# A graph attention's logits, segment maxima and sum put into one pass, on one core

**Trace summary.** One profiled execution on the slowest core, in us unless ns is written; L12 is line 12 of the kernel. 1 busy time (PEld: TensorE's weight loads), 2 busy tenths in 40 slices (PEclk: granted clock), 3 DMA queues, 4 the chain that ended last, 5 costly groups with the idle time before them and its releaser, 6 DMA issues. The chain is left out here.

```text
span 5744.1 us, 84912 instructions
## 1 busy us (share of the span) xinstructions
PE 4507.0 (78%) x23463; PEld 3518.0 (61%) x23464; DVE 3166.8 (55%) x8580; ACT 1771.2 (31%) x4408; POOL 3176.6 (55%) x2964
## 2 busy tenths in 40 slices
PE   3878568699986888899978789377377888688788
PEld 2778546577744665568667656255364777577655
DVE  5656567534246887331342389598636555455464
ACT  1000068233315777110013344276131222122231
POOL 1777777678756776000022367675345777677610
PEclk8555589799998999999979855599598999899988
DMA  3999756200027777458556556597265888688700
GB/s 107 330 341 327 234 169 211 54 1 1 1 67 215 236 236 228 147 180 275 179 186 192 164 176 213 181 338 280 83 212 160 261 265 259 197 265 263 242 28 28
DMA packets 661989, 1081.95 MB, mean 188 GB/s; under 512 B 98289, under 2 KB 451962, under 8 KB 661526
## 3 DMA queue, kind: packets, MB, share of 16 engines
q1 hardware_dynamic: 347958, 519.32, 28.9%
q0 software_dynamic: 136576, 358.73, 20.9%
q10 hardware_dynamic: 177120, 199.91, 9.7%
HBM read 767.22 MB, written 309.95 MB: 188 GB/s over the span
## 5 line engine op out<-in xcount | busy, mean ns | idle before, releaser
L2918 POOL DMA_INDIRECT max_rows<-tab,src_r x784 | 741.4, 946 | 282.1 <-issue 228.2
L404 POOL DMA_INDIRECT counts<-put_n,put_at x400 | 565.4, 1414 | 201.8 <-issue 134.8
L2960 PE MATMUL ps_t<-ident,max_rows 128*128 128x128 f32 x3136 | 426.9, 293 | 145.7 <-DMA max_rows<-tab,src_r 145.1
L3015 DVE TENSOR_TENSOR_SCAN run<-same,run,ps_t 128x256 f32<-128x256 bf16 x392 | 271.5, 734 | 467.6 <-PE ps_t L2960 467.6
L2960 PEld LDWEIGHTS ps_t<-ident,max_rows 128*128 128x128 f32 x3136 | 395.5, 205 | 173.9 <-DMA max_rows<-tab,src_r 173.6
L1094 POOL DMA_INDIRECT pair_rows<-tab_kv,src_a x416 | 400.3, 962 | 176.6 <-issue 117.0
L1365 POOL DMA_INDIRECT late_rows<-tab,src_a x416 | 414.6, 997 | 146.2 <-issue 118.5
L748 POOL DMA_INDIRECT logit_rows<-tab,src_a x416 | 419.6, 1009 | 126.6 <-issue 114.7
L1880 PE MATMUL ps_a<-side,blocks 128*128 128x512 f32 x1950 | 460.3, 392 | 0.8 <-PE ps_a L1880 0.6
L2995 ACT ACTIVATE back<-ps_b 128x512 f32<-128x512 f32 x392 | 212.8, 594 | 804.3 <-PE ps_b L2972 804.3
L1880 PEld LDWEIGHTS ps_a<-side,blocks 128*128 128x128 f32 x1950 | 366.1, 188 | 83.1 <-issue 3.1
(11 more groups left out here) (539 smaller groups left out, 10384.4 us busy)
## 6 DMA issues: line engine op xcount, KB each, us to landing
blocks<-counts SPq DMA_DIRECT2D x390, 320.0 KB
seg_rows<-back ACTq DMA_DIRECT2D x196, 512.0 KB, 5.0
slot_rows<-logit_rows ACTq DMA_DIRECT2D x104, 512.0 KB
edge_rows<-slot_rows SPq DMA_DIRECT2D x104, 512.0 KB
slot_rows<-late_rows SPq DMA_DIRECT2D x104, 512.0 KB
sum_rows<-slot_rows SPq DMA_DIRECT2D x104, 512.0 KB
counts<-zeros ACTq DMA_DIRECT2D x130, 320.0 KB
wf<-in_L_ffn_W SPq DMA_DIRECT2D x57, 512.0 KB
```

What stands on the lines that cost most here:

```text
L404: nc.gpsimd.indirect_dma_start(out=g.counts, out_offset=bass.IndirectOffsetOnAxis(ap=g.put_at[:, j:j + 1], axis=0), in_=g.put_n[:, j:j + 1 ...
L2918: nc.gpsimd.indirect_dma_start(out=rows[:, b * Q + j, :], out_offset=None, in_=table, in_offset=bass.IndirectOffsetOnAxis(ap=g.src_r[:, n ...
L2960: ins = t.matmul(ps_t[:, n % R, h, at:at + P], rows[:, b * Q + 2 * h + j, c * P:(c + 1) * P], g.ident[:], start=False, stop=c == KD - 1 an ...
L3015: v.tensor_tensor_scan(run[:, b, c, 0:HG], same[:, b, 0:HG], ps_t[:, n % R, 0, c * HG:(c + 1) * HG], run[:, (b - 1) % Q, c, GP - 1:GP], AL ...
```

**Starting point.**

- median of three runs: 5746.16 us (5743.18 to 5751.95)
- profiled execution: 5745.89 us, span 5744.1 us
- TensorE (PE) busy: 4507.0 us (78%)
- VectorE (DVE) busy: 3166.8 us (55%)
- GpSimd (POOL) busy: 3176.6 us (55%)
- ScalarE (ACT) busy: 1771.2 us (31%)
- DMA: 1081.95 MB, mean 188 GB/s

**Task.**

```
ft = (norm(x) @ W_fc) in 8 heads of 32
e  = leaky_relu(eh[src] + ee + et[dst], 0.2)    # eh, et: per head sums of ft with attn_h, attn_t; ee from edge_attr
ex = exp(e - segment_max(e, dst)[dst])
x += segment_sum(ft[src] * ex / segment_sum(ex, dst)[dst], dst) + bias
x += sum over 8 dense experts (two hidden layers, relu) weighted by a softmax
```

**Change tried.**

`edge_attend` takes the place of `edge_logits`, `segment_max`, `bulk` and `edge_sum` in the first layer. GpSimd gathers each group's rows into a ring of twelve groups, and they stay in SBUF until VectorE has multiplied them. A chunk's logits are summed in PSUM turned, so that each of 16 steps x 8 heads is a partition; the chunk's maxima are scanned there, carried on from a running maximum, and earlier sums are rescaled by a factor for the one tile that a chunk may share with the one before. The selection matrices both come from ScalarE, the product of features and weights runs on VectorE, and zero fills are spread over ScalarE's loop. Sums lag seven groups behind. The flags of steps that no boundary breaks go through DRAM once (`flag_steps`) and are loaded a chunk at a time (`line`).

`Columns` replaces `pair_work`: two accumulating comparisons a column, one with all earlier columns, one with the rest of its block of 40. 120 columns are done in the attention, ten a step; 280 in `experts`, two behind each add. `put_counts` waits for the list of a block, and for the columns 40 before in parts of ten, instead of for all. The puts are split 0, 38, 344, 400 over the stages instead of 0, 24, 54, 360, 400. `moe_x` moves from `slot_rows` to `counts`.

```diff
-PUT0, PUT1, PUT2 = 24, 54, 360
+PUT1, PUT2 = 38, 344
+COUNTED = 3 * BK
+PUTS, PART = 4, BK // 4
@@ put_counts
-        if j and j % BK == 0:
-            pool.wait_ge(g.put, 16 * j)
+        if j == lo or j % BK == 0:
+            pool.wait_ge(g.listed, j // BK + 1)
+        part = j // PART
+        if j % PART == 0 and part >= PUTS:
+            pool.wait_ge(g.put[part % PUTS], 16 * PART * (part // PUTS))
@@ Columns
+    def tally(self, dve, j):
...
+        dve.wait_ge(self.tallied, max(o.at - 2, 0))
+        o.then(v.tensor_scalar(self.equal[:, at, 0:j + 1], place[:, 0:j + 1], place[:, j:j + 1], 0.0, ALU.is_equal, ALU.add,
+                               accum_out=g.put_n[:, j:j + 1]))
+        if j + 1 < EC:
+            o.then(v.tensor_scalar(self.near[:, at, 0:end - j - 1], place[:, j + 1:end], place[:, j:j + 1], 0.0, ALU.is_equal, ALU.add,
+                                   accum_out=self.later[:, j % BK:j % BK + 1]))
@@ edge_attend, GpSimd
+                for n in range(NG):
+                    if n >= R:
+                        pool.wait_ge(weighed, n - R + 1)
+                    for j in range(Q):
+                        nc.gpsimd.indirect_dma_start(
...
@@ edge_attend, SP
+                for n in range(Q):
+                    load(n)
+                for side in range(2):
+                    of = g.cut_slots[side:side + SLOTS].rearrange("(c r l) -> r c l", r=CS, l=P)
+                    for r in range(CS):
+                        sp.dma_start(cuts[r * H:(r + 1) * H, side, :, :], of[r].partition_broadcast(H)).then_inc(cuts_in, 16)
@@ edge_attend, ScalarE
+                for i in range(NG + LAG):
+                    m = i - LAG
+                    if i + 2 < NG:
+                        pick(i + 2)
+                    if 0 <= m + 2 < NG:
+                        measure(m + 2)
+                    if 0 <= m + 1 < NG:
+                        choose(m + 1)
+                    if i % Q == 2:
+                        if 0 < i // Q <= NCH:
+                            exponents(i // Q - 1)
+                        if i < NG:
+                            bring(i // Q)
+                    if i % Q == 3 and i < NG:
+                        scale(i // Q)
+                    if 0 <= m + 1 < NG:
+                        widen(m + 1)
+                    if i < NG:
+                        for k in range(i * FILLS // NG, (i + 1) * FILLS // NG):
+                            fill(k)
@@ edge_attend, VectorE
+                    for j in range(Q):
+                        k = (m - 1) * Q + j
+                        if 0 <= k < STEPS:
+                            add(k, tiles[0][j])
+                        if j == 0 and 0 <= m < NG:
+                            weigh(m)
+                        if r == 2 and j == 1 and 0 < c <= NCH:
+                            lower(c - 1)
+                        if j == 2 and i + 2 < NG:
+                            slot_in(i + 2)
+                    if r == 3 and 0 < c <= NCH:
+                        rescale(c - 1, tiles[1][0])
+                    if r == 3 and c < NCH:
+                        leak(c)
+                        peak(c, 0)
+                        peak(c, 1)
+                    elif r == 0 and 0 < c <= NCH:
+                        carry(c - 1)
+                        give(c - 1)
+                    elif r == 1 and 0 < c <= NCH:
+                        settle(c - 1, 0)
+                        settle(c - 1, 1)
+                    for left in range(left, min(left + 10, COUNTED)):
+                        columns.tally(dve, left)
+                    left = min(left + 1, COUNTED)
@@ edge_attend, TensorE
+                def total(m, j):
...
+                    t.matmul(ps_a[:, k % 4, 0:C], sel[:, m % 2, j, :], msg[:, m % 2, j, :], start=True, stop=True).then_inc(summed, 1)
@@ experts, VectorE
                         ins.then_inc(added, 1)
+                        for left in range(left, min(left + 2, EC)):
+                            columns.tally(dve, left)
+                        left = min(left + 1, EC)
@@ gnn0
-        edge_logits(nc, g, g.tab8, D + 8, et, logits, 0, D, attr_w=wee[:], pairs=True)
...
-        edge_sum(nc, g, None, tail.acc, weights, heads=8)
+        edge_attend(nc, g, g.tab8, et, wide, tail.acc)
```

More of the change, by code:

```diff
@@ L771, in _ @@
             def _(pool):
[L772 to L782 removed]
+                columns.dumps()
@@ new lines, in _ @@
+                for n in range(Q):
[4 more added lines that the diff above has]
+                        sp.dma_start(cuts[r * H:(r + 1) * H, side, :, :], of[r].partition_broadcast(H)).then_inc(cuts_in, 16)
+                flags = g.flag_steps.rearrange("(s c r) -> s c r", s=2, r=CS)
+                sp.wait_ge(flagged, 2)
+                with nc.allow_non_contiguous_dma("one number a step"):
+                    for side in range(2):
+                        sp.dma_start(flags[side].rearrange("c r -> r c"), through[0:P:H, side, :]).then_inc(flags_out, 16)
@@ new lines, in _ @@
+                v.tensor_scalar(minus[:], g.pidx[:], -1.0, None, ALU.mult).then_inc(ready, 1)
+                v.memset(slid[:], 0.0).then_inc(blank, 1)
+                dve.wait_ge(blank, 1)
+                slot_in(0)
+                slot_in(1)
+                v.memset(ones[:], 1.0).then_inc(cleared, 1)
+                v.memset(wts[:, :, :, H:H + 1], 1.0).then_inc(cleared, 1)
+                v.memset(acc[:, :, 0:C], 0.0).then_inc(cleared, 1)
+                o.then(v.memset(over[:], -BIG))
@@ new lines, in _ @@
+                dve.wait_ge(spread, 1)
+                v.tensor_scalar(first[:], ps_a[:, 0, 0:NCH], g.pidx[:], None, ALU.is_equal).then_inc(placed, 1)
+                columns.begin(dve)
+                left = 0
+                tiles = [None, None]
+                for i in range(NG + LAG + 1):
+                    c, r, m = i // Q, i % Q, i - LAG
+                    tiles = [tiles[1], loaded(nc, mybir.EngineType.DVE, g.tile_row, m * Q, Q, NT - 1) if 0 <= m < NG else None]
+                    for j in range(Q):
+                        k = (m - 1) * Q + j
[22 more added lines that the diff above has]
+                    left = min(left + 1, COUNTED)
@@ L1705, in segment_max, with _ @@
         with nc.Block() as block:
-            if puts[1]:
-                @block.gpsimd
-                def _(pool):
-                    put_counts(nc, g, pool, *puts)
-            if late is not None:
-                @block.gpsimd
-                def _(pool):
-                    for n in range(*gathers):
-                        late.gather(pool, n)
+            @block.gpsimd
+            def _(pool):
+                for n in range(*gathers):
+                    late.gather(pool, n)
             @block.sync
@@ L1721, in _ @@
                     sp.dma_start(cut[c * H:(c + 1) * H, :], at.partition_broadcast(H)).then_inc(cut_in, 16)
-                if late is not None:
-                    for n in range(gathers[0] - 1, gathers[1] - 1):
-                        late.store(sp, n)
+                for n in range(gathers[0] - 1, gathers[1] - 1):
+                    late.store(sp, n)
                 sp.wait_ge(cut_in, 16 * C)
@@ L3466, in build @@
         g.filled = nc.alloc_semaphore("filled")
-        g.put = nc.alloc_semaphore("put")
+        g.listed = nc.alloc_semaphore("listed")
+        g.put = [nc.alloc_semaphore(f"put{n}") for n in range(PUTS)]
         with Phase(nc) as ph:
```

605 lines of the change are left out of this document (328 added, 277 removed).

**Outcome.** The kernel now needs 3.5% less time.

The changed kernel takes 5549.04 us (median, 5548.33 to 5549.89); the kernel before, on the same chip, 5749.06 us. The ratio is 0.9653, with a 95% interval of 0.9642 to 0.9665: 200 us less. The forecast was 5511, 38 us under that. The profiled execution took 5549.89 us, its span is 5547.5 us, so 196.6 us came off the span of 5744.1.

A forecast was written before the change was run, and what follows sets the result against it. GpSimd's gathers, 5.28 us a group, were taken to pace the new attention stage: 628 us against 883.3, 255 saved. 5744.1 - 255 + 19 (experts) + 1 = 5509 us span, so 5511 us; range 5440 to 5590.

The forecast's parts named there:

- The start: Attention stage before its loop: 32 flag loads at 0.35 us, landing, reductions; loop starts about 42 us in (38 to 52).
- Steps 0 to 11: First attention steps, ten tallies each at 0.48 us: 90 us in sum, group 17 at 133 us, GpSimd stalled 48 us.
- The steady group: Attention loop, four steps: VectorE needs 4.7 us, hidden under four gathers at 1.32 us, 5.28 us; 87 groups take 459 us.
- 5.7 to 5.8 with every hop seen in full: Upper bound of a steady group, with four round trips a chunk to TensorE and ScalarE of about 1 us each.
- the forecast's own sign against itself: Forecast is wrong if gathers wait for the ring after step 12 too, VectorE or ScalarE being over 5.28 us.
- The end: Attention stage's close: 34 us from last gather to last add, taken from the next layer's attention.
- Puts and experts: Moved puts fit their stages; late tallies at three of four expert iteration boundaries cost 19 us (8 to 40).
- The shared port at full price: Rival, attention: each gather waits for the rest of any product or scan it meets; +24 us, 5535; chance 0.12.
- The free start: Rival, attention: tallies overlap, flags land at 38, groups take 5.02 us; stage 574, experts +8, 5446 us; chance 0.13.
- The lower clock: Rival, attention: TensorE stays at the lower clock level, 6.4 us a group; stage 732, total 5615 us; chance 0.08.
- Tallies bind the experts: Rival, expert stage: tallies cost 1.2 us each, so bursts outlast the period; 60 us instead of 19, 5552; chance 0.07.
- Slower: Rival, attention: engines hand groups round instead of overlapping, 8.5 us a group; stage 943, total 5826 us; chance 0.03.

The follow-up runs named there:

- a quick loop: Changed kernel with the product covering 4 of 32 features a head from group 2 on; ratio 0.9566 to the kernel before.
- the pairs above: Kernels with the same attention code: the changed kernel, products 5.293 us apart at clock 0.98, and experts' tallies moved, 5.345 at 0.96.
- the thin products: Changed kernel with the product cut to an eighth of its elements from group 2 on; ratio 0.9566 to the kernel before.
- the kernel with rearranged tallies: Changed kernel with 60 tallies before the flags, 20 in steps 0 to 9, 320 behind each expert iteration's first 32 adds; 5496.54 us.
- the last kernel: Rearranged tallies, flags' stores on ScalarE's queue, plus flag loads split between SP (ahead) and ScalarE, 36 tallies early, 44 in steps; 5488.31 us.

**Why the prediction was right, and where it was off.**

**The whole.** Faster, and by mechanism: the stores and the reading back went, DMA stayed hidden (share 0.68, forecast 0.7), the experts paid. The time lay within the range and outside the forecast's own 5490 to 5530, by terms:

| term of the stage | forecast | measured |
|---|---|---|
| start to loop | 42 | 50.1 |
| loop to group 17 | 91 | 91.7 |
| 87 groups | 459 | 466.3 |
| last gather to last add | 36 with landing | 56.7 |
| sum | 628 | 664.9 |

**The start** was mis-sized at the price of a flag load, 0.35 for 0.73. The text held the price of 0.62 beside it as "they would be 20"; the measured 23.5 lies past that too. Flags first brought group 17 in 7.9 us earlier, so it was on the path.

**Steps 0 to 11** came right in the sum and wrong in its parts. The 120 tallies, 58 us at the forecast's 0.48 each, took some 45 at 0.37; what is left of the 91, put at 33 us, took 47. And they did not stand alone on the path: with 100 of them gone 24 us went, not 48. The steps with 20 tallies, 42 us by the forecast's terms, took 67.5, and VectorE was idle for 30 of them. Behind the tallies lay the load of group 4's locations and the line, both behind the flags' stores on SP's queue. The prediction didn't walk that queue past the flags; moving the stores showed part of it, and the last section what the stores themselves do.

**The steady group, "VectorE 4.7 us, under 5.28".** This is the step that failed, though its term was only 7 us off. Of the 4.7, some 4.25 were work, for 4.4 us busy in the trace, and 0.45 waits (0.25 a group, 0.8 a chunk), for 0.9 us idle: the waits for TensorE and ScalarE were put too low, and taken for something that hides under the gathers. The loop needs 5.24 us with no gathers at all. By its side stood the bound of "5.7 to 5.8 with every hop seen in full": the truth lies between, since TensorE, ScalarE and VectorE do wait for one another, and few of these hops are hidden. The gathers' 5.28 came out, but it is no price of theirs: with a short product they need 5.04, and beside the same product they took 0.07 more each in a loop of 5.29 us and 0.05 in one of 5.19. They go at the products' pace (last section). So the forecast's own sign against itself, gathers that wait for the ring, showed only 6.5 us, and a wrong reason looked right; that the two rates agree within 1% is that coupling and not a confirmation.

**The end** is where that reason cost time: +21 against 36. The 34 us were taken from a stage whose gathers pace it. Here the stall at the start, which the prediction had, lets GpSimd run ahead to the ring's limit, and the loop never catches up: at 5.19 us a group (no slot copies) the tail was still 54.7. At 12 groups of ring the tail is 54 to 57 us in every kernel with its whole product, at 16 it is 75.5, and with a quick loop 31.

**Puts and experts.** +16.4 for +19 hides two errors of opposite sign. The tallies at the ends of iterations cost 23.2: 15 of TensorE's idle time, for the 19 forecast, and 8 of its busy time at a granted clock of 0.97 instead of 1.00, which the sum didn't have. Against it stood "the drains every 40 columns that go are cover, no gain": there was a gain, most of the 6.8 us, since in the kernel before the puts ended after the last add (1623.88 against 1619.69) and held up the next stage. The "519 of 545" left out what the drains themselves took: from the first put to the end of the last it was 540.9 us, 117 of them between puts, against 93.6 between the same 306 puts in the changed kernel.

**The rivals.** *The shared port at full price*, +24, gave a time near the measured one (5535) by luck: that a gather waits for the rest of a product is what the rows show (last section), but the mean excess stayed 0.07, and the missing time lies in the start and the end. *The free start* is refuted by gathers of 1.016 us and a loop that began 50 us in. *The lower clock* too: 0.96 to 0.98 from 360 to 750 us, as the full clock in the earlier trace rows had promised. *Tallies bind the experts*: no; moved off the ends they cost nothing. *Slower*: the engines overlap, though less than I took.

What stays open: which link of the round sets 5.24 us. Taking 0.94 us of product away won 0.40 a group, taking 0.5 us of copies away won 0.10 or less. TensorE's wait for the product (78.7 us in 400) points at product and totals; no run changed the order of the two, and none held the granted clock, so what the 0.96 to 1.00 of these kernels cost the loop is known only from the pairs above.

**What to carry to other kernels.**

When two engines look almost equally loaded, the time is decided by what one of them can make up: add up the round trips of the slower-looking loop before calling it hidden, and count a stall at the start again at the end if the ring stays full. That one engine follows another's pace does not show which of them sets it; leaving out one's work does. Work to be hidden behind another engine belongs where that engine has slack in order, not in sum: 280 tallies cost 23 us where some lay at the iterations' ends, and nothing a dozen adds earlier. For a queue with a wait in it, list everything that leaves behind the wait.

**What the runs showed of the hardware.**

What holds a gather up is sharp in the trace. Two gathers of GpSimd, and the product of VectorE that met the first, in the changed kernel:

```profile
289.87 1.47 POOL L839 DMA_INDIRECT edge_rows<-tab,src_a  x1 [0.30 <-issue]
291.64 0.95 POOL L839 DMA_INDIRECT edge_rows<-tab,src_a  x1 [0.30 <-issue]
```
```profile
289.30 1.22 DVE L983 TENSOR_TENSOR msg<-edge_rows,wts 128x1024 f32<-128x1024 f32 x1
```

The gather began 0.57 us into the product and ended at 291.34, 0.82 us after the product's end (290.52). Of the 336 gathers from number 80 on, 76 began more than 0.05 us after a product's start and before its end; they ended 0.81 to 0.94 us after its end, however early they began, up to 1.96 us long. The 14 that began within 0.05 us of the product's start took their usual 0.95. So a gather pays the rest of the product, not a share of it.

This ties the gathers to the products. The next gather starts 1.12 us after the end of the product that held one, and the following ones 1.25 us apart; the fourth falls into the next product and is held in its turn. The 76 held gathers met 76 different products, mostly four gathers apart. Four gathers need 5.0 us and get 5.29, which is 0.07 each; in the loop of 5.19 us it comes to 0.05, and both were measured. As an estimate from these numbers (1.12 + 3 x 1.25 = 4.87 us after a product's end, 6.09 after its start, where the next product must be running, 1.22 us long), GpSimd makes just four gathers a product as long as products come 4.9 to 6.0 us apart. In these runs only the thin products, 0.29 us long and 4.90 apart, let it go at 5.04.

The Trainium skill, page "SBUF — State Buffer", section "Who interferes with whom", says that a VectorE instruction with two SBUF inputs contends with a GpSimd instruction that reads SBUF, and, of VectorE's mode with two ports, that the first to issue holds the shared pair for its whole instruction and the other is blocked. The held gathers agree, with 0.81 us and more after the product's end. The other way round the trace does not: 62 of the 81 products that began between 290 and 725 us did so while a gather was under way, and they took 1.22 us as in the kernel without gathers. The same section infers that a product of this kind would not stop descriptor generation; the gathers of up to 1.96 us speak against that.

The other surprise is what two small stores of one number a descriptor (1.6 KB each) do. Behind them, four attribute loads that leave SP in 0.62 us each elsewhere took 7.48 us, and 10.38 in the kernel with rearranged tallies. It is not SP's queue alone. The changed kernel behind the stores and after, and the kernel with the stores on ScalarE's queue:

```profile
177.00:186.00 9.00, 4.96 (x32) 4.58 (x30) 5.74 (x68) 1.35 (x3) 6.79 (x8) 0.87 0.94 75
187.00:193.00 6.00, 1.71 (x7) 1.42 (x7) 5.03 (x58) 1.55 (x3) 0.00 (x0) 0.50 0.90 311
```
```profile
175.00:185.00 10.00, 8.18 (x53) 7.81 (x51) 5.56 (x49) 5.77 (x10) 6.62 (x7) 0.77 0.97 85
```

For some ten microseconds the DMA engines were busy for 0.94 and 0.97 of the time and moved 75 and 85 GB/s, against 311 right after; GpSimd's gathers, on a queue of their own, took 1.9 us a packet of 4224 bytes (178 to 184 us) where 0.26 is usual. With the stores on ScalarE's queue (gone by 175.35 us), group 6's locations left SP's queue at 180.60 and were there only at 193.54; group 11's took 4.0 us. In the last kernel the same followed: 0.90 busy and 86 GB/s from 171 to 178 us, 394 GB/s from 179 on. So a move to another queue helps what can leave ahead of the stores, and not what comes behind them. No run leaves the stores out, so the cause is argued from the order of events; the zero fills that start at about the same time go on after 187 us without this.
